# Both heads' score and maximum products as side-by-side 64-row products in a two-layer attention kernel

**Profile.** The page is one execution under the profiler, slowest core; times in us unless marked ns, Lnnn a source line. Parts: engine busy times, 40 slices in busy tenths (PEclk is TensorE's granted clock), DMA queues, the critical chain, the costliest instruction groups (busy, mean ns, idle before and its releaser), DMA issues.

```text
span 4675.7 us, 68565 instructions
## 1 busy us (share of the span) xinstructions
PE 4482.9 (96%) x17344; PEld 2461.3 (53%) x17344; DVE 3487.1 (75%) x5532; ACT 2297.6 (49%) x3681; POOL 2478.9 (53%) x1940
## 2 busy tenths in 40 slices
PE   7999999999999999999989999999999999999999
PEld 5555465554655546555455454555546555465554
DVE  6877878778777786777867678586786767768676
ACT  4545545455453554535545445353553535445354
POOL 4636636366363663636626546364663636646365
PEclk9999999999999999999989999999999999999999
DMA  2010010200101001020020100101001010110101
GB/s 74 19 60 28 21 58 19 60 28 21 58 19 60 28 24 55 19 60 28 26 93 23 53 31 28 51 24 62 28 26 53 19 60 28 44 35 26 60 23 50
DMA packets 126921, 184.10 MB, mean 39 GB/s; under 512 B 8848, under 2 KB 74512, under 8 KB 125968
## 3 DMA queue, kind: packets, MB, share of 16 engines
q1 hardware_dynamic: 126480, 179.00, 11.7%
HBM read 145.42 MB, written 33.55 MB: 38 GB/s over the span
## 4 chain that ended last, share of the span: by engine, by line
PE 74%; DVE 16%; issue 8%; ACT 1%; POOL 1%; DVEq 0%; DMA 0%; ACTq 0%; SPq 0%; POOLq 0%
PE acc_ps L500 13%; PE max_ps L528 10%; PE scores_ps L486 10%; PE k_ps L403 8%; PE scores_ps L488 7%; PE q_ps L403 7%; DVE half_max L850 6%; PE max_ps L465 5%; DVE inv_sum L879 4%; PE k_ps L448 4%; PE q_ps L448 3%; PE k_ps L512 2%; PE gen_ps L465 2%; DVE wqk L760 2%; PE gen_ps L474 2%
## 5 line engine op out<-in xcount | busy, mean ns | idle before, releaser
L1073 POOL TENSOR_TENSOR e_sum<-e_sum,e 128x512 f32<-128x512 f32 x1536 | 2064.1, 1369 | 215.0 <-ACT e L685 214.7
L685 ACT ACTIVATE e<-scores_ps 128x512 f32<-128x512 f32 x2048 | 1195.4, 596 | 1069.6 <-PE scores_ps L488 955.0
L1070 POOL TENSOR_TENSOR e_sum<-e 128x512 f32<-128x512 f32 x256 | 330.3, 1293 | 1644.7 <-ACT e L685 1644.7
L850 DVE TENSOR_REDUCE half_max<-max_ps 128x1 f32<-128x512 f32 x1408 | 948.4, 684 | 266.1 <-PE max_ps L465 230.3
L500 PE MATMUL acc_ps<-e,v 128*64 128x512 f32 x4096 | 1104.6, 618 | 0.0
L486 PE MATMUL scores_ps<-q_both,k_sets 128*128 128x512 f32 x2048 | 903.7, 441 | 54.9 <-ACT e L685 51.5
L488 PE MATMUL scores_ps<-q_low,k_sets 128*128 128x512 f32 x2048 | 803.9, 393 | 0.0
L486 PEld LDWEIGHTS scores_ps<-q_both,k_sets 128*128 128x128 f32 x2048 | 383.1, 187 | 786.6 <-ACT e L685 699.8
L465 PE MATMUL max_ps<-k_sets,q_both 128*128 128x512 f32 x1408 | 559.2, 397 | 24.8 <-issue 23.0
L879 DVE RECIPROCAL inv_sum<-k_ps 128x128 f32<-128x128 f32 x512 | 485.5, 948 | 21.2 <-PE k_ps L512 18.2
L674 ACT ACTIVATE q_low<-gen_ps 1x512 fp32r<-1x512 f32 x256 | 150.4, 588 | 668.9 <-PE gen_ps L474 665.8
(11 more groups left out here) (73 smaller groups left out, 4160.0 us busy)
## 6 DMA issues: line engine op xcount, KB each, us to landing
wqk_raw<-in_wqk SPq DMA_DIRECT2D x134, 256.0 KB, 2.6
x_in<-in_x SPq DMA_DIRECT2D x64, 512.0 KB, 3.4
x_in<-middle SPq DMA_DIRECT2D x64, 512.0 KB, 3.5
x_res<-in_x SPq DMA_DIRECT2D x64, 256.0 KB, 2.9
middle<-y_out SPq DMA_DIRECT2D x64, 256.0 KB, 2.4
x_res<-middle SPq DMA_DIRECT2D x64, 256.0 KB, 3.0
out<-y_out SPq DMA_DIRECT2D x64, 256.0 KB, 2.0
heads_out<-in_x SPq DMA_DIRECT2D x4, 512.0 KB, 7.0
```

The source lines that it names most:

```text
L685: nc.scalar.activation(e[:, h % RING, :], scores_ps[:, h % 2, :], ACT.Exp).then_inc(exp_done.sem, 1)
L850: nc.vector.tensor_reduce(half_max[:, half, it, head:head + 1], max_banks[m % 3], AX_X, ALU.max, negate=True).then_inc(max_done.sem, 1)
L1070: nc.gpsimd.tensor_tensor(total, e[:, head, :], new, ALU.add).then_inc(sum_done.sem, 1)
L1073: nc.gpsimd.tensor_tensor(total, total, new, ALU.add).then_inc(sum_done.sem, 1)
```

**Starting point.**

- time, median of 3 runs: 4677.7 us (4677.04 to 4681.61)
- span of the profiled execution: 4675.7 us
- TensorE matmul (PE) busy: 4482.9 us, 96%
- weight loads (PEld) busy: 2461.3 us, 53%
- VectorE (DVE) busy: 3487.1 us, 75%
- ScalarE (ACT) busy: 2297.6 us, 49%
- GpSimd (POOL) busy: 2478.9 us, 53%
- chain that ended last: PE 74%, DVE 16%, issue 8%, ACT 1%, POOL 1%

**Task.**

```
x = group_norm(hidden)                          # 32 groups
q, k, v = x @ wq.T + bq, x @ wk.T + bk, x @ wv.T + bv
scores = einsum('bhid,bhjd->bhij', q * scale, k)
probs = softmax(scores)
ctx = einsum('bhij,bhjd->bhid', probs, v)
# layer 0: layer_norm(ctx @ wo.T + bo) + residual
# layer 1: proj_w @ ctx + proj_b + residual
```

**Change tried.** q and k keep the layout of the projection: head 0 in partitions 0 to 63, head 1 in 64 to 127, with high and low parts in tensors of their own. A score step takes both heads and one tile of 128 keys: four products of 64 rows for each head (high-high, low-high, high-low, and the maximum by rows of ones), issued alternately for the two heads into the two banks. The maximum takes one 64-row product for each head (high-high only), and one reduction on VectorE reads both banks. One exp and one GpSimd addition handle both heads. The maximum is no longer split into two parts. Buffers, waits and the order of the steps follow from that.

```diff
-RING = 8
-ADDS = 2 * (KT - 1)
-MAX_STEPS = 2 * 2 * HALF // P
+RING = 4
+ADDS = KT - 1
+MAX_STEPS = 2 * HALF // P
...
+MAX_BEFORE = (0, 0, 0, 0, 1, 0, 1, 0)
+MAX_BEHIND = (0, 1, 1, 1, 1, 1, 1, 0)
+
+K_CHUNKS = {1: (0, 1), 2: (2, 3)}
+Q_CHUNKS = {0: (2, 3)}
+K_SPLIT_AFTER = 5
+Q_SPLIT_AFTER = 1
 W_HIGH_AFTER = 10
 W_LOW_AFTER = 11
 STATS_AFTER = (0, 1)
 CONTEXT_AFTER = 0
-SUM_AFTER = 9
+SUM_AT = 4
...
-        q_both = sb("q_both", [P, 2, 2, HALF], F32R)
-        q_low = sb("q_low", [P, 2, 2, HALF], F32R)
-
-        k_sets = sb("k_sets", [P, 2, 2, 2, T], F32R)
-        k_parts, k_ones = k_sets[:, 0], k_sets[:, 1]
+        q_high = sb("q_high", [P, 2, HALF], F32R)
+        q_low = sb("q_low", [P, 2, HALF], F32R)
+        m_rows = sb("m_rows", [P, 2, HALF], F32R)
+        k_high = sb("k_high", [P, 2, T], F32R)
+        k_low = sb("k_low", [P, 2, T], F32R)
         v = sb("v", [P, KT, C])
-        e = sb("e", [P, RING, HALF])
+        e = sb("e", [P, RING, 2, HALF])
...
                 def max_step(b, u, m):
 
-                    half, it, head = m // MAX_HALF, m // 2 % QUERY_TILES, m % 2
-                    if m < 2:
-                        pe.wait_ge(q_high.sem, q_high.at(layer, b, 2 * u + head + 1))
+                    half, it = m // MAX_HALF, m % QUERY_TILES
+                    if m == 0:
+                        pe.wait_ge(q_high_done.sem, q_high_done.at(layer, b, u + 1))
                     if m % MAX_HALF == 0:
-                        pe.wait_ge(k_high.sem, k_high.at(layer, b, 4 * (u // 2) + 2 * half + 2))
-                        pe.wait_ge(k_low_done.sem, k_low_done.at(layer, b, 4 * (u // 2) + 2 * half + 2))
-
-                    pe.wait_ge(max_done.sem, max_done.at(layer, b, MAX_STEPS * u + max(m - 2, 0)))
-                    if m % 3 == 2:
-                        fill_gen((max_done, max_done.at(layer, b, MAX_STEPS * u + m + 1)))
-                    pe.matmul(max_banks[m % 3], q_both[:, u % 2, head, columns_of(it)],
-                              k_parts[:, u // 2 % 2, head, columns_of(half, HALF)], start=True, stop=True)\
-                        .then_inc(max_acc.sem, 1)
+                        pe.wait_ge(k_high_done.sem, k_high_done.at(layer, b, 2 * (u // 2) + half + 1))
+
+                    pe.wait_ge(max_done.sem, max_done.at(layer, b, MAX_STEPS * u + m))
+                    for head in range(2):
+                        mm = pe.matmul(max_ps[:, head, :], q_high[OWN[head], u % 2, columns_of(it)],
+                                       k_high[OWN[head], u // 2 % 2, columns_of(half, HALF)], start=True, stop=True)
+                    mm.then_inc(max_acc.sem, 1)
...
-                def score_step(b, u, h):
-
-                    head, ring, keys = h % 2, u % 2, columns_of(h // 2)
-                    if h < 2:
-                        pe.wait_ge(m_high.sem, m_high.at(layer, b, 2 * u + h + 1))
-                        pe.wait_ge(m_low.sem, m_low.at(layer, b, 2 * u + h + 1))
-                        pe.wait_ge(q_low_done.sem, q_low_done.at(layer, b, 2 * u + h + 1))
-
-                    pe.wait_ge(exp_done.sem, exp_done.at(layer, b, max(STEPS * u + h - 1, 0)))
-                    pe.matmul(scores_ps[:, h % 2, :], k_parts[:, u // 2 % 2, head, keys],
-                              q_both[:, ring, head, :], start=True, stop=False)
-                    pe.matmul(scores_ps[:, h % 2, :], k_ones[:, u // 2 % 2, head, keys],
-                              q_low[:, ring, head, :], start=False, stop=True).then_inc(s_acc.sem, 1)
+                def score_step(b, u, jt):
+
+                    ring, pair, keys = u % 2, u // 2 % 2, columns_of(jt)
+                    if jt == 0:
+                        pe.wait_ge(k_low_done.sem, k_low_done.at(layer, b, 2 * (u // 2) + 2))
+                    pe.wait_ge(exp_done.sem, exp_done.at(layer, b, KT * u + jt))
+                    for n in range(4):
+                        if jt == 0 and n == 2:
+                            pe.wait_ge(q_low_done.sem, q_low_done.at(layer, b, u + 1))
+                        if jt == 0 and n == 3:
+                            pe.wait_ge(m_done.sem, m_done.at(layer, b, u + 1))
+                        for head in range(2):
+                            own = OWN[head]
+                            lhs = (k_high[own, pair, keys], k_low[own, pair, keys],
+                                   k_high[own, pair, keys], one_rows[own, :])[n]
+                            rhs = (q_high, q_high, q_low, m_rows)[n][own, ring, :]
+                            mm = pe.matmul(scores_ps[:, head, :], lhs, rhs, start=n == 0, stop=n == 3)
+                    mm.then_inc(s_acc.sem, 1)
...
-                        for h in range(STEPS):
-                            score_step(b, u, h)
+                        for jt in range(KT):
                             if not last:
-                                for m in max_steps_after(u, h):
+                                for m in maxes_before(jt):
                                     max_step(b, u + 1, m)
-                            if h >= 4 and h % 2 == 0:
-                                value_step(b, u, h // 2 - 2)
-                            if h == STEPS - 1:
-                                value_step(b, u, KT - 2)
+                            score_step(b, u, jt)
                             if not last:
-                                if h < 2:
-                                    q_tile(b, u + 1, (h + 2,))
-                                for half in range(2):
-                                    chunk = h + STEPS * (u % 2) - K_AFTER[half]
-                                    if 0 <= chunk < CT and u < UNITS - 2:
-                                        k_tile(b, u // 2 + 1, half, (chunk,))
-
-                            if h == SUM_AFTER and u > 0 and u != UNITS - 2:
+                                for m in maxes_behind(jt):
+                                    max_step(b, u + 1, m)
+                                if jt in Q_CHUNKS:
+                                    q_tile(b, u + 1, Q_CHUNKS[jt])
+                                if jt in K_CHUNKS and u < UNITS - 2:
+                                    k_tile(b, u // 2 + 1, u % 2, K_CHUNKS[jt])
+                            if (u, jt) == (4, 1):
+                                group_means(b + 1)
+                            if (u, jt) == (5, 1):
+                                group_vars(b + 1)
+                            if jt > 0:
+                                value_step(b, u, jt - 1)
+                            if jt == SUM_AT and u > 0 and u != UNITS - 2:
...
-                        if u + 2 < UNITS:
-                            q_tile(b, u + 2, (1,))
-                        elif not last:
+                        if u == UNITS - 2:
...
-                def split_k(b, pair, half, head):
-
-                    own, ring = OWN[head], pair % 2
+                def split_k(b, pair, half):
                     act.wait_ge(k_acc.sem, k_acc.at(layer, b, 2 * pair + half + 1))
-                    act.wait_ge(s_acc.sem, s_acc.at(layer, b, max(2 * STEPS * (pair - 1), 0)))
-                    both = k_ps[own, :].rearrange("p (a n) -> p a n", a=1).broadcast_to([D, 2, HALF])
-                    nc.scalar.activation(k_sets[own, :, ring, head, columns_of(half, HALF)], both,
-                                         ACT.Identity, bias=bk[own, pair % PAIRS:pair % PAIRS + 1]).then_inc(k_high.sem, 1)
-
-                def split_q(b, u, head):
-
-                    own, ring, pair = OWN[head], u % 2, u // 2 % PAIRS
+                    act.wait_ge(s_acc.sem, s_acc.at(layer, b, max(2 * KT * (pair - 1), 0)))
+                    nc.scalar.activation(k_high[:, pair % 2, columns_of(half, HALF)], k_ps[:, :], ACT.Identity,
+                                         bias=bk[:, pair % PAIRS:pair % PAIRS + 1]).then_inc(k_high_done.sem, 1)
+
+                def split_q(b, u):
+                    pair = u // 2 % PAIRS
                     act.wait_ge(q_acc.sem, q_acc.at(layer, b, u + 1))
-                    act.wait_ge(s_acc.sem, s_acc.at(layer, b, max(STEPS * (u - 1), 0)))
-                    for place in (own, OTHER[head]):
-                        op = nc.scalar.activation(q_both[place, ring, head, :], q_ps[own, :],
-                                                  ACT.Identity, bias=bqs[own, pair:pair + 1])
-                    op.then_inc(q_high.sem, 1)
-
-                def split_max(b, u):
+                    act.wait_ge(s_acc.sem, s_acc.at(layer, b, max(KT * (u - 1), 0)))
+                    nc.scalar.activation(q_high[:, u % 2, :], q_ps[:, :], ACT.Identity,
+                                         bias=bqs[:, pair:pair + 1]).then_inc(q_high_done.sem, 1)
+
+                def take_max(b, u):
                     act.wait_ge(mt_acc.sem, mt_acc.at(layer, b, u + 1))
-                    act.wait_ge(s_acc.sem, s_acc.at(layer, b, max(STEPS * (u - 1), 0)))
-                    for head in range(2):
-                        row = MAX_ROWS[head][0]
```

(180 more changed lines are left out.)

21 lines of the change are left out of this document (3 added, 18 removed).

**Outcome.** Run time went up by 12.7%.

The changed kernel took 5271.5 us (median of 4 runs, 5265.5 to 5282.2) against 4679.7 us, a ratio of 1.1265 (95% interval 1.125 to 1.1281): 592 us slower.

What follows compares the result with a forecast made beforehand. TensorE was taken to set the pace (74% of the chain that ended last, VectorE 16%). Terms -236 - 80 + 150 + 130 = -36 us gave 4,640 us, range 4,470 to 4,880; faster 0.49, slower 0.43.

Steps and rivals of the forecast that it cites:

- Two 64-row products at the price of one: On TensorE, the two 64-row products of a pair run at the same time, so a pair costs 0.23 us; assumed, not measured.
- The rival that was named as the strongest: On TensorE, own weight loads let pairs overlap only partly: 0.27 us each, 236 us given back, near 4,880 us; slower 0.43.
- The saving of 236 us: On TensorE, a unit's 48 full products become 40 pairs: 8 x 0.23 us x 128 units less.
- 150 us for changes of array shape: On TensorE, 0.20 us each: four more changes a unit (100 us), sixteen more before each image's first unit (50 us).
- VectorE relieved by 371 us, worth 80 us: VectorE loses the maximum's splitting and half the q and k splits, 371 us; by its chain share about 80 us less.
- Waits for the maximum banks, put at 130 us: Without three rotating banks, a pair of maxima waits for two reductions of 0.68 us: about 1 us a unit, 130 us.
- One exp of both heads hidden behind the other work: One exp for both heads, about two of 596 ns, hides behind the value step and the maxima, adding nothing.

**Why the prediction was wrong.**

**The main cause.** The change made TensorE wait for VectorE, in two ways that work on each other. First, GpSimd adds both heads' exp in one instruction of 1024 columns (2.4 us) instead of two of 512 (1.3 us each). VectorE instructions that take their operands from SBUF stand still while it runs: the weight split (two tensors from SBUF) went from 1060 to 2227 ns, the normalisation (one) from 1383 to 2596 ns. Taking the wide addition back alone brought the changed kernel from 5271.5 to 4905.1 us, 366 of the 592 us; putting it alone into the kernel before cost 306 us. Second, the maxima lost their third bank and use two at once, so the next pair waits until VectorE has reduced the last, and for whatever stands before that reduction. The two overlap: moving the weight split away from the last maxima, with the wide addition kept, brought the kernel to 4940.3 us, and both edits together to 4814.6 us, 457 us less and not 366 + 331. With reductions over 64 instead of 512 columns on top of both, which leaves most of the keys out of the maximum, it took 4512.6 us. In the changed kernel TensorE's waits rose from 190 to 663 us in all, and they dragged its clock down: 553 us at 1.2 GHz against 44, at most 254 us of loss.

**Two 64-row products at the price of one: right.** This was the assumption said to carry the forecast. A pair took 0.23 us in the chain. The rival that was named as the strongest, partly overlapping pairs at 0.27 us, was wrong (and at 0.27 us the 40 pairs of each unit would have given back 205 us, not the whole 236). The strongest way to the other side lay elsewhere, in the waits.

**The saving of 236 us, less 150 us for changes of array shape: about right, somewhat pessimistic.** In the run with short reductions TensorE's waits were 165 us, 190 in the kernel before, and the kernel was 165 us faster, so TensorE's own work fell by some 140 us rather than 86. Each score step pays about 0.2 us beyond its four pairs. The Trainium skill, "TensorEngine Tiling (Array Packing)", Key Properties, says that changing the tiling mode drains TensorE; the traces agree in that time is lost there, up to 0.2 us at a change. The forecast took too many such changes: counted in the traces, the array shape changes 2240 times in the kernel before and 2736 times in the changed one, 496 more, where the forecast has 768 more. At its own 0.20 us, an estimate, 496 changes cost 99 us, and 236 less 99 is 137 us.

**VectorE relieved by 371 us, worth 80 us: the first step that failed.** The forecast took 371 us of splitting off VectorE and let TensorE's chain gain its share of that. The instructions did go, but VectorE's busy time fell only by 220 us (3487 to 3267), although reducing two banks at once saved another 135 us, because others grew: the weight split by 156 us, the normalisation by 78 us in total, the scaling of the context by 34 us. TensorE gained nothing from it: its waits rose. The step that failed is that the forecast took every duration of VectorE as its own; GpSimd's wider addition stood in the diff, and no term of the sum was for it. The Trainium skill, "SBUF — State Buffer", Who interferes with whom, states that a VectorE instruction with two SBUF inputs contends with a GpSimd instruction that reads SBUF, and calls the lock on the ports they share exclusive. The traces agree: the 112 weight splits of the changed kernel that began during an addition all ended about 0.55 us after it did, one of them 2.53 us long in place of 0.68, while reductions from PSUM kept their length. The normalisation reads one tensor from SBUF and was held in the same way: 48 of its 64 instructions began during an addition, and all of them ended about 0.55 us after it.

**Waits for the maximum banks, put at 130 us: the term that was mis-sized.** It measured 469 us of idle time in the changed kernel. The estimate counted a plain reduction against the 1.01 us of a value step, which leaves the 0.3 to 0.4 us waits that are seen; those under 0.5 us make 99 us in all. It left out that other VectorE work stands between two reductions: 151 waits of 1.5 to 2.9 us make 335 us.

**The clock: no term at all.** In the kernel before it was at its lower level for 44 us, so nothing in its profile asked for one. In the changed kernel it fell right behind waits of about 2 us (0.50 behind one of 2.35 us). That the lighter products lower it by themselves is excluded: with the waits nearly removed, the same products left 72 us at the lower level.

**One exp of both heads hidden behind the other work: right.** TensorE's waits for exp were 31 us, 52 before.

The terms don't add up exactly: waits of 473 us more and up to 254 us for the clock, less 140 us of work, make at most 587 us of the 605 us between the two profiled spans, and idle time in the trace probably understates each wait, as a matmul's record reaches into it (not shown by a run). What the third maximum bank alone is worth was not tried, as the changed kernel has no bank left for it.

**What to carry to other kernels.**

When a change merges small instructions on GpSimd, look at the VectorE instructions with SBUF operands that run beside them, and at what waits behind those: a merged instruction that saves work on an idle engine can cost it on the critical one. When two operations start to share one pair of buffers, the time between them must cover everything that the reader's engine does in between, not the reading alone. Look also at what was placed between two such uses: here the placing of one weight split was worth 331 us. On TensorE a wait of some 2 us can be paid again in the clock behind it.

**What the runs showed of the hardware that was not expected.**

- A 2.35 us wait in work that is otherwise dense was followed by 1.2 GHz, and one just as long in the next unit was not. In all, the clock fell 110 times in the 128 units, each time in or right behind an idle stretch of over 1.5 us, which gave 553 us at the lower level.
- Two GpSimd instructions of 512 columns back to back leave VectorE far less held up than one of 1024 columns: its weight split took 1447 against 2227 ns, though GpSimd was busy for longer (2457 against 2242 us).
